# An int8 feed-forward layer behind a projection: last phase reordered, and x added to the result by accumulating DMAs

## The chip, the cores and the metric

The kernel runs on all 8 cores of one Trainium2 chip. Each core works on one of the 8 batches (512 tokens of 2048 features) with its own copy of both weight matrices; nothing is exchanged between cores. The metric is the device time of the slowest core, in microseconds (us). Three runs of the kernel before gave 276.61, 277.48 and 277.54 us, median 277.48. A change of under about 0.5% (1.4 us) can't be told from no change here.

## The reference

```python
def reference(x, itok, cond_weight, lora_A, lora_B_w, ffn_weight):
    # conditioned projection with a low-rank addition, chosen by label
    y = einsum('bsd,od->bso', x, cond_weight)
    low = einsum('bsd,bdr->bsr', x, lora_A[itok])
    y = y + einsum('bsr,or->bso', low, lora_B_w) * 0.5
    # int8 product: both sides quantised per row, symmetric
    w_int8, w_scale = quantise(ffn_weight)     # scale = max|row| / 127
    y_int8, y_scale = quantise(y)
    z = matmul(y_int8, w_int8.T) * y_scale * w_scale.T
    return x + z
```

All tensors are float32. `x` is needed twice: as input of the first product, and at the very end, where it is added to the result.

## The kernel before, in words

It is written engine by engine, with semaphores by hand; the order of each engine's instructions is the order of the code, and no scheduler changes it.

**First product.** The weight `w` comes in 16 blocks k of 128 output features (1088 KB each, `load_w`, SyncE's queue, two raw slots). Float32 accuracy is had from halves: ScalarE finds the block's largest size (`w_sum`, L372), GpSimd takes it over the partitions (`w_over_partitions`, L323), VectorE makes a scale of it (`w_scales`, L532 to L537), ScalarE writes the high half (`w_high`, L377), VectorE the low half (`w_low`, L541). TensorE multiplies with three products per chunk (`products`, L790 to L792), adds the low-rank part (`lora_up`, L800) and leaves `y` by blocks. The work of TensorE comes in units u: blocks 0 to 12 are one unit of 512 tokens each; blocks 13, 14 and 15 are cut in two halves of 256 tokens, first all three blocks for the first half (units 13 to 15), then all three for the second (units 16 to 18). ScalarE takes each unit out of PSUM (`take_y`, L388 and L389), VectorE keeps the largest sizes (`y_largest`, L577).

**The second weight, beside it.** `w2` comes in 16 blocks j of 1 MB (`load_w2`, two raw slots). VectorE takes the largest per row (`w2_largest`, L582), GpSimd over the partitions (`w2_over_partitions`, L328), VectorE makes scale and bytes (`w2_scales`, L588, L590, L594), ScalarE turns bytes into bf16 (`round_w2`, L394). In the loop over k, block j = k - 4 is done in the same turn as block k of the first product. Blocks 12 to 15 of `w2` are left for the time after the loop.

**Quantising y.** When a half of the tokens is complete, TensorE turns the largest sizes (`turn_tops`, L823), VectorE makes scales (`half_scales`, L601 to L610), TensorE spreads the factors (`spread_factors`, L829), VectorE writes bytes (`quantise`, L618), ScalarE bf16 (`y_to_ints`, L400). `turn_tops` and `spread_factors` are put between two chunks of a product that is running.

**Second product.** 16 result tiles n = (q, t) of 128 tokens t by 512 features q (`out_unit`, L844), 16 matmuls each, in four PSUM banks. `out_unit(n)` waits until tile n - 4 + 1 counted from the start has been taken, until the blocks of `w2` of its q are rounded (4, 8, 12 or 16 of them), and until its tokens are quantised. VectorE's `finish(n)` scales the tile into one of 8 `result` slots (L628), then adds `x_again` (L633); SyncE stores it (L298). `x_again`, 4 MB, is loaded in four DMAs of 1 MB that SyncE issues behind all `w2` blocks and behind the last unit of the first product, into the place of `x_halves`.

The order of the code behind the loop, on VectorE (the part in which `x_again` is first used):

```python
            half_scales(1)
            finish(0)
            quantise(2)
            quantise(3)
            finish(1)
            finish(2)
            w2_scales(14)
            finish(3)
            w2_largest(15)
            w2_scales(15)
```

## Time and profile before

| | |
|---|---|
| median of three runs | 277.48 us (276.61 to 277.54) |
| the profiled execution | 276.66 us |
| its slowest core, 5, first to last instruction | 274.9 us |
| the other cores | 266.4 to 273.7 us |
| TensorE busy | 250.2 us (91%) |
| VectorE busy | 218.9 us (80%) |
| ScalarE, GpSimd busy | 144.4 us (53%), 32.1 us (12%) |
| moved by DMA | 47.66 MB, mean 173 GB/s |

The span of the slowest core is 1.76 us shorter than the execution's own time; what lies outside the span is start and end of the program. All times below count from the first instruction of the core that is read. PE is TensorE, DVE VectorE, ACT ScalarE, POOL GpSimd; SPq is the queue of DMA issues of SyncE. In a row of the timeline the first number is the start, the second how long it lasted, and in brackets stands the idle time of the engine before it with what ended it. "PEclk" is the share of the full 2.4 GHz that TensorE's clock was granted.

### The profile page before, as it was taken

To read this page: it belongs to the slowest core of one execution; us is meant where nothing else is said; L and a number is where in the kernel's file an instruction comes from. 1 tells how busy PE (TensorE), PEld (TensorE's weight loads), DVE (VectorE), ACT (ScalarE), POOL (GpSimd) and SP (SyncE) were. 2 spreads that over 40 slices of the span, in tenths; PEclk is the share of its full clock that TensorE was granted. 3 is DMA by queue.
4 is the path that set the end of the run, shared out by engine and by line. 5 is a ranking of instruction groups with operands and counts; after the bars stand their busy time and mean duration, and the time that the engine had idled before them with its cause. 6 is when DMAs were issued, how large, how long until landed. Compare 5 with 4: busy or idle time off the path is not lost.

```text
span 274.9 us, 3210 instructions; the slowest of 8 cores (266.4 to 274.9 us)
## 1 busy us (share of the span) xinstructions
PE 250.2 (91%) x1257; PEld 142.4 (52%) x1257; DVE 218.9 (80%) x251; ACT 144.4 (53%) x150; POOL 32.1 (12%) x39
## 2 busy tenths in 40 slices
PE   0599999999999999999999999777999989599992
PEld 0387778764444444444444448656984434234440
DVE  1464798999999999999999999989899199864442
ACT  2696839467386687678679669443363062200000
POOL 0110000012131311212122131111011000100000
PEclk9999999999999999999999999979999999869998
DMA  6997070792434855855765675044402994042222
GB/s 96 309 320 244 7 289 35 224 306 103 163 141 176 277 196 171 303 173 178 279 212 191 229 241 200 30 153 155 143 12 104 296 355 163 0 152 78 79 76 78
DMA packets 9743, 47.66 MB, mean 173 GB/s; under 512 B 1216, under 2 KB 1216, under 8 KB 5376
## 3 DMA queue, kind: packets, MB, share of 16 engines
q1 hardware_dynamic: 9648, 47.19, 50.8%
q0 software_dynamic: 80, 0.26, 0.3%
q8 instruction: 10, 0.16, 0.2%
q14 instruction: 5, 0.04, 0.1%
HBM read 43.25 MB, written 4.19 MB: 173 GB/s over the span
## 4 chain that ended last, share of the span: by engine, by line
DVE 49%; issue 19%; PE 11%; DMA 8%; ACT 4%; POOL 4%; SPq 3%; POOLq 0%; DVEq 0%
DVE w_part L582 11%; PE bank L844 11%; DVE w_halves L541 11%; DMA w_raw<-w 8%; DVE w_inverse L590 5%; DVE w_bytes L594 4%; POOL w_scale L328 4%; DVE y_tops L577 4%; DVE x_halves L522 3%; DVE x_raw L517 2%; DVE y L618 2%; DVE b_stack L493 2%; ACT x_abs L349 1%; DVE w_scale L588 1%; SPq L261 1%
## 5 line engine op out<-in xcount | busy, mean ns | idle before, releaser
L790 PE MATMUL bank<-x_halves,w_halves 128*128 128x512 f16 (+1 forms) x240 | 81.6, 340 | 4.1 <-DVE w_halves L541 4.1
L791 PE MATMUL bank<-x_halves,w_halves 128*128 128x512 f16 (+1 forms) x240 | 81.5, 339 | 0.0
L792 PE MATMUL bank<-x_halves,w_halves 128*128 128x512 f16 (+1 forms) x240 | 81.4, 339 | 0.0
L844 PE MATMUL bank<-w_ints,y_ints 128*128 128x512 bf16 x256 | 59.0, 393 | 4.0 <-DVE result L628 3.1
L844 PEld LDWEIGHTS bank<-w_ints,y_ints 128*128 128x128 bf16 x256 | 25.5, 101 | 36.3 <-issue 5.2
L394 ACT ACTIVATE w_ints<-w_bytes 128x2048 bf16<-128x2048 int8 x16 | 30.4, 1900 | 25.0 <-DVE w_bytes L594 25.0
L377 ACT ACTIVATE w_halves<-w_raw,w_factor 128x2048 f16<-128x2048 f32 x13 | 26.0, 2001 | 24.8 <-DVE w_factor L537 24.8
L594 DVE TENSOR_TENSOR w_bytes<-w_raw,w_inverse 128x2048 int8<-128x2048 f32 x16 | 36.7, 2292 | 0.6
L582 DVE TENSOR_REDUCE w_part<-w_raw 128x128 f32<-128x2048 f32 x16 | 36.4, 2277 | 0.0
L790 PEld LDWEIGHTS bank<-x_halves,w_halves 128*128 128x128 f16 x240 | 23.7, 99 | 24.3 <-issue 6.9
L792 PEld LDWEIGHTS bank<-x_halves,w_halves 128*128 128x128 f16 x240 | 23.7, 99 | 18.4
L791 PEld LDWEIGHTS bank<-x_halves,w_halves 128*128 128x128 f16 x240 | 23.7, 99 | 17.2
L541 DVE SCALAR_TENSOR_TENSOR w_halves<-w_raw,w_factor,w_halves 128x2048 f16<-128x2048 f32 x13 | 30.5, 2345 | 0.0
L323 POOL PARTITION_ALL_REDUCE w_all<-w_top x13 | 18.2, 1400 | 96.2 <-ACT w_ints L372 53.7
L628 DVE SCALAR_TENSOR_TENSOR result<-bank,y_scale,w_scale 128x512 f32<-128x512 f32 x16 | 12.0, 748 | 15.6 <-PE bank L844 15.6
L372 ACT ACTIVATE w_ints<-w_raw 128x2048 bf16<-128x2048 f32 x11 | 21.0, 1909 | 5.7 <-DMA w_raw<-w 5.7
L328 POOL PARTITION_ALL_REDUCE w_scale<-w_part x16 | 11.4, 711 | 93.8 <-DVE w_part L582 93.8
L730 PE MATMUL bank<-early_high,w_early 128*128 128x512 f32 x32 | 11.0, 463 | 9.8 <-ACT early_high L346 9.7
L633 DVE TENSOR_TENSOR result<-result,x_again 128x512 f32<-128x512 f32 x16 | 11.1, 692 | 6.5 <-DMA x_again<-x 5.9
L590 DVE RECIPROCAL w_inverse<-w_scale 128x128 f32<-128x128 f32 x16 | 15.3, 953 | 0.6
L400 ACT ACTIVATE y_ints<-y 128x1024 bf16<-128x1024 int8 x8 | 8.3, 1055 | 14.0 <-DVE y L618 13.7
L353 ACT ACTIVATE x_halves<-x_raw 128x1024 f16<-128x1024 f32 x8 | 8.4, 1053 | 11.8 <-DVE x_raw L517 11.8
(88 smaller groups left out, 273.1 us busy)
## 6 DMA issues: line engine op xcount, KB each, us to landing
w_raw<-w SPq DMA_DIRECT2D x16, 1024.0 KB, 5.0
w_raw<-w SPq DMA_DIRECT2D x14, 1088.0 KB, 6.3
x_raw<-xt SPq DMA_DIRECT2D x8, 512.0 KB, 11.0
x_again<-x SPq DMA_DIRECT2D x4, 1024.0 KB, 14.1
out<-result SPq DMA_DIRECT2D x16, 256.0 KB, 2.0
w_raw<-w SPq DMA_DIRECT2D x6, 256.0 KB, 8.8
w_raw<-w SPq DMA_DIRECT2D x2, 320.0 KB, 17.4
labels<-label SPq DMA_DIRECT2D x1, 0.5 KB, 8.9
```

Of the source, the lines that this page charges most:

```text
L328: nc.gpsimd.partition_all_reduce(w2_scale[:, j * P:(j + 1) * P], w2_part[:, j % 2, :], P, bass.bass_isa.ReduceOp.max).then_inc(w2_top_read ...
L372: copy(scratch(k), w_block(k).rearrange("p (c n) -> p c n", c=C), ACT.Abs, accum_out=w_top[:, k:k + 1]).then_inc(w_top_ready, 1)
L377: copy(half(k, 0), w_block(k), ACT.Copy, scale=w_factor[:, k:k + 1]).then_inc(w_high_ready, 1)
L394: copy(w2_ints[:, q, :, m * P:(m + 1) * P].rearrange("p (c l) n -> p c l n", l=2), w2_bytes[:, :, :, :].rearrange("p c n l -> p c l n"), A ...
L541: v.scalar_tensor_tensor(out=half(k, 1), in0=w_block(k), scalar=w_factor[:, k:k + 1], in1=half(k, 0), op0=ALU.mult, op1=ALU.subtract).then ...
L582: v.tensor_reduce(w2_part[:, j % 2, :], w2_raw[:, at, :, :, :].rearrange("p c n l -> p n c l"), AX_XY, ALU.max, apply_absolute_value=True) ...
L590: step(v.reciprocal(w2_inverse[:, j % 2, :], scale))
L594: v.tensor_tensor(w2_bytes[:, :, :, :], w2_raw[:, j % RAW_SLOTS, :, :, :], w2_inverse[:, j % 2, :].unsqueeze(1).unsqueeze(3).to_broadcast( ...
L790: mm(bank, wh[:, c, :], x_halves[:, 0, c, cols], start=c == 0, stop=False)
L791: mm(bank, wh[:, c, :], x_halves[:, 1, c, cols], start=False, stop=False)
L792: mm(bank, wl[:, c, :], x_halves[:, 0, c, cols], start=False, stop=False)
L844: last = mm(bank[:, :], y_ints[:, c, t * P:(t + 1) * P], w2_ints[:, q, c, :], start=c == 0, stop=c == C - 1)
```

## The change

1. `x_again`, its four loads and VectorE's addition (L633) are gone. In their place SyncE copies `x` to `out`, DRAM to DRAM, in four DMAs of 1 MB (128 rows t), issued in the loop over k behind `load_w2` at k = 6, 8, 10 and 12. `finish(n)` is then one instruction. The tile goes out from GpSimd's queue by `add_result(n)`, a DMA that adds to what stands in `out`; it waits for the copy of its rows (`x_placed`) and for `o_taken`.
2. In the last two turns of the loop `w2_largest` and `w2_scales` are taken out and put behind both `w_low`; `w2_largest(10)` is now the first of the work on `w2` after `w_low(15)`. `round_w2` moves with it.
3. Behind the loop, `w2_scales(12)` and everything on `w2` blocks 13 to 15 moves behind the last `quantise`, in turns with `finish`.
4. `turn_tops` and `spread_factors` stand at other chunks.

```diff
@@ SyncE
             for k in range(6, NB):
                 load_w(k)
                 load_w2(k - LAG)
-            for j in range(NB - LAG, NB):
-                load_w2(j)
-            sp.wait_ge(y_done, UNITS)
-            for t in range(NT):
-                sp.dma_start(x_again[:, t, :], x[t * P:(t + 1) * P, :]).then_inc(x_again_loaded[t], DMA)
-            for n, (q, t) in enumerate(out_units):
-                sp.wait_ge(result_ready, n + 1)
-                sp.dma_start(out[t * P:(t + 1) * P, q * BANK:(q + 1) * BANK], result[:, n % RESULTS, :]
-                             ).then_inc(result_stored[n % RESULTS], DMA)
...
+                if k % 2 == 0 and k < 6 + 2 * NT:
+                    t = (k - 6) // 2
+                    sp.dma_start(out[t * P:(t + 1) * P, :], x[t * P:(t + 1) * P, :]).then_inc(x_placed[t], DMA)
+            load_w2(12)
...
@@ GpSimd
+            def add_result(n):
+                q, t = out_units[n]
+                pool.wait_ge(x_placed[t], DMA)
+                pool.wait_ge(o_taken, n + 1)
+                nc.gpsimd.dma_start(out[t * P:(t + 1) * P, q * BANK:(q + 1) * BANK], result[:, n % RESULTS, :],
+                                    accum_op=ALU.add).then_inc(result_stored[n % RESULTS], DMA)
...
             for j in range(NB - LAG, NB):
                 w2_over_partitions(j)
+                for n in {12: (), 13: (0, 1), 14: (2, 3, 4), 15: (5, 6)}[j]:
+                    add_result(n)
+            for n in range(7, len(out_units)):
+                add_result(n)
@@ VectorE
-                dve.wait_ge(o_taken, n + 1)
-                dve.wait_ge(x_again_loaded[t], DMA)
-                v.tensor_tensor(result[:, n % RESULTS, :], result[:, n % RESULTS, :], x_again[:, t, cols], ALU.add
-                                ).then_inc(result_ready, 1)
...
+            w_scales(15)
+            w_low(14)
+            b_low(14)
+            y_largest(11)
+            w_low(15)
...
@@ TensorE
-                products(u, {half_done[0]: {6: lambda: turn_tops(0)}, half_done[0] + 1: {6: lambda: spread_factors(0)}}.get(u))
+                products(u, {half_done[0]: {9: lambda: turn_tops(0)}, half_done[0] + 1: {2: lambda: spread_factors(0)}}.get(u))
...
-                out_unit(n, {0: {12: lambda: turn_tops(1)}, 1: {10: lambda: spread_factors(1)}}.get(n))
+                out_unit(n, {0: {12: lambda: turn_tops(1)}, 1: {5: lambda: spread_factors(1)}}.get(n))
```

**First place: VectorE at the end of the loop.** Before, from the low half of block 13 on. `w_halves` is what `w_low` writes, `w2_part` is of `w2_largest`, `w2_bytes` of `w2_scales`, `w_factor` of `w_scales`.

```order
L541 SCALAR_TENSOR_TENSOR w_halves2_67<-w_raw_57,w_factor_87,w_halves2_67 128x2048
L493 SCALAR_TENSOR_TENSOR b_stack_81<-w_raw_57,w_factor_87,b_stack_81 64x128
L577 TENSOR_TENSOR y_tops_80<-abs_ps1,y_tops_80 128x512
L582 TENSOR_REDUCE w2_part_69<-w2_raw_59 128x128
L532 TENSOR_SCALAR w_power_85<-w_all_84 128x1
L535 TENSOR_SCALAR w_unscale_86<-w_power_85 128x1
L537 RECIPROCAL w_factor_87<-w_unscale_86 128x1
L588 TENSOR_SCALAR w2_scale_72<-w2_scale_72 128x128
L590 RECIPROCAL w2_inverse_70<-w2_scale_72 128x128
L594 TENSOR_TENSOR w2_bytes_68<-w2_raw_59,w2_inverse_70 128x2048
L541 SCALAR_TENSOR_TENSOR w_halves0_65<-w_raw_57,w_factor_87,w_halves0_65 128x2048
```

These rows are the turn of k = 14: `w_low(14)` first, `w_low(15)` last, and the whole work on block 10 of `w2` between them. In the changed kernel (its lines are numbered anew):

```order
L606 TENSOR_TENSOR w2_bytes_67<-w2_raw_58,w2_inverse_69 128x2048
L544 TENSOR_SCALAR w_power_84<-w_all_83 128x1
L547 TENSOR_SCALAR w_unscale_85<-w_power_84 128x1
L549 RECIPROCAL w_factor_86<-w_unscale_85 128x1
L553 SCALAR_TENSOR_TENSOR w_halves2_66<-w_raw_56,w_factor_86,w_halves2_66 128x2048
L505 SCALAR_TENSOR_TENSOR b_stack_80<-w_raw_56,w_factor_86,b_stack_80 64x128
L589 TENSOR_TENSOR y_tops_79<-abs_ps1,y_tops_79 128x512
L553 SCALAR_TENSOR_TENSOR w_halves0_64<-w_raw_56,w_factor_86,w_halves0_64 128x2048
L505 SCALAR_TENSOR_TENSOR b_stack_80<-w_raw_56,w_factor_86,b_stack_80 64x128
L589 TENSOR_TENSOR y_tops_79<-abs_ps0,y_tops_79 128x512
L594 TENSOR_REDUCE w2_part_68<-w2_raw_58 128x128
```

The low halves of blocks 14 and 15 now stand two small instructions apart, and the scale of block 15 (`w_scales(15)`) stands ahead of both, where before it stood between them.

**Second place: SyncE's queue in the loop**, at k = 6 and 7 of the changed kernel.

```order
L264 DMA w_raw_56<-w 128x2176
L271 DMA w2_raw_58<-w2 128x2048
L292 DMA out<-x 16x16384
L264 DMA w_raw_56<-w 128x2176
L271 DMA w2_raw_58<-w2 128x2048
```

The copy, 16 rows of 64 KB, stands behind one `w2` block and ahead of the next block of `w`; there are four such places, one in every second turn.

**Third place: GpSimd behind the loop**, changed kernel; the rows `ISA` are the maximum over the partitions of a block of `w2` (10 to 13, then 14, then 15).

```order
L323 ISA w2_scale_71<-w2_part_68 128x128 x4
L330 DMA out<-result_70 128x512 x2
L323 ISA w2_scale_71<-w2_part_68 128x128
L330 DMA out<-result_70 128x512 x3
L323 ISA w2_scale_71<-w2_part_68 128x128
L330 DMA out<-result_70 128x512 x11
```

Before, no DMA stood among them. Now blocks 14 and 15 of `w2` wait on GpSimd behind two and three additions to `out`.

## Rows read from the trace of the kernel before

**Rows 1.** Waits of TensorE, whole span: waiter, what for, us in total, times, longest.

```profile
PE low_ps L823 <- DVE y_tops L577: 1.6, 1, 1.6
PE bank L844 <- ACT y_ints L400: 0.9, 1, 0.9
```

**Rows 2.** Timeline of TensorE from unit 13 on.

```profile
170.97 0.36 PE L800 MATMUL bank<-low_stack,b_stack 128*128 128x256 f32 x1
176.34 0.36 PE L800 MATMUL bank<-low_stack,b_stack 128*128 128x256 f32 x1
180.37 0.37 PE L790 MATMUL bank<-x_halves,w_halves 128*128 128x256 f16 x1 [3.67 <-DVE w_halves L541]
...
239.02 30.72 PE L844 MATMUL bank<-w_ints,y_ints 128*128 128x512 bf16 x128 [3.09 <-DVE result L628]
```

**Rows 3.** TensorE by stretches: length, busy (instructions), PEclk, DMA share, GB/s.

```profile
239.00:245.00 6.00, 5.98 (x15) 0.50 0.40 150
...
180.00:187.00 7.00, 6.63 (x47) 0.76 0.32 130
```

**Rows 4.** Timeline of VectorE: end of the loop, then the last tiles.

```profile
158.00 2.34 DVE L541 SCALAR_TENSOR_TENSOR w_halves<-w_raw,w_factor,w_halves 128x2048 f16<-128x2048 f32 x1
...
167.94 2.35 DVE L541 SCALAR_TENSOR_TENSOR w_halves<-w_raw,w_factor,w_halves 128x2048 f16<-128x2048 f32 x1
...
173.50 0.14 DVE L532 TENSOR_SCALAR w_power<-w_all 128x1 int32<-128x1 int32 x1
...
218.90 0.69 DVE L633 TENSOR_TENSOR result<-result,x_again 128x512 f32<-128x512 f32 x1 [5.93 <-DMA x_again<-x]
...
266.33 0.75 DVE L628 SCALAR_TENSOR_TENSOR result<-bank,y_scale,w_scale 128x512 f32<-128x512 f32 x1 [1.98 <-PE bank L844]
...
269.78 0.75 DVE L628 SCALAR_TENSOR_TENSOR result<-bank,y_scale,w_scale 128x512 f32<-128x512 f32 x1 [1.98 <-PE bank L844]
270.57 0.69 DVE L633 TENSOR_TENSOR result<-result,x_again 128x512 f32<-128x512 f32 x1
```

**Rows 5.** Timeline of ScalarE and GpSimd on core 5: block 15 of `w`.

```profile
167.07 1.91 ACT L372 ACTIVATE w_ints<-w_raw 128x2048 bf16<-128x2048 f32 x1 [0.65 <-DMA w_raw<-w]
...
169.16 1.33 POOL L323 PARTITION_ALL_REDUCE w_all<-w_top  x1 [4.72 <-ACT w_ints L372]
```

**Rows 6.** The same on core 6.

```profile
168.53 1.91 ACT L372 ACTIVATE w_ints<-w_raw 128x2048 bf16<-128x2048 f32 x1 [2.08 <-DMA w_raw<-w]
...
170.63 0.35 POOL L323 PARTITION_ALL_REDUCE w_all<-w_top  x1 [6.14 <-ACT w_ints L372]
```

**Rows 7.** Groups of instructions: form, count, busy us, mean ns, idle before.

```profile
L594 DVE TENSOR_TENSOR w_bytes<-w_raw,w_inverse 128x2048 int8<-128x2048 f32 x16 | 36.7, 2292 | 0.6
L582 DVE TENSOR_REDUCE w_part<-w_raw 128x128 f32<-128x2048 f32 x16 | 36.4, 2277 | 0.0
...
L590 DVE RECIPROCAL w_inverse<-w_scale 128x128 f32<-128x128 f32 x16 | 15.3, 953 | 0.6
...
L618 DVE TENSOR_TENSOR y<-y,spread_ps 128x1024 int8<-128x1024 f32 x8 | 9.2, 1215 | 0.0
```

**Rows 8.** SyncE's queue in one turn of the loop (a block of `w2`, one of `w`).

```profile
158.10 0.33 SPq L273 DMA_DIRECT2D w_raw<-w  x1
160.80 0.33 SPq L266 DMA_DIRECT2D w_raw<-w  x1
```

**Rows 9.** DMA while `x_again` comes, two stretches of core 4, one of core 5.

```profile
210.00:212.00 2.00, 1.00 1.00 422
214.00:220.00 6.00, 1.00 0.96 284
...
214.00:220.00 6.00, 1.00 0.99 279
```

**Rows 10.** The stores (KB each, us to landing), and GpSimd's only DMA.

```profile
out<-result SPq DMA_DIRECT2D x16, 256.0 KB, 2.0
...
13.87 1.30 POOL L318 DMA_INDIRECT a_raw<-lora_a,a_row  x1 [0.31 <-POOL a_row L316]
```

More of the change, by code:

```diff
@@ L115, in build_program @@
         x_abs = at("x_abs", [P, C, T], BF16, at_x + 16 * K)
-        x_again = at("x_again", [P, NT, D], F32, at_x)
         y = at("y", [P, NB, T], F32, at_y)
@@ L168, in build_program @@
         w2_loaded = [sem(f"w2_loaded{s}") for s in range(RAW_SLOTS)]
-        x_again_loaded = [sem(f"x_again_loaded{t}") for t in range(NT)]
+        x_placed = [sem(f"x_placed{t}") for t in range(NT)]
         early_high_ready = sem("early_high_ready")
@@ L338, in _ @@
                 w2_over_partitions(j)
+                for n in {12: (), 13: (0, 1), 14: (2, 3, 4), 15: (5, 6)}[j]:
+                    add_result(n)
+            for n in range(7, len(out_units)):
+                add_result(n)
+            for n in range(RESULTS):
+                pool.wait_ge(result_stored[n], DMA * len(range(n, len(out_units), RESULTS)))
         @block.scalar
@@ L444, in _ @@
                     w_sum(k + 1)
-                round_w2(k - LAG - 1)
+                if k < NB - 2:
+                    round_w2(k - LAG - 1)
+            round_w2(9)
             take_y(13)
             take_y(14)
+            round_w2(10)
+            take_y(15)
+            take_y(16)
             round_w2(11)
-            take_y(15)
-            round_w2(12)
-            take_y(16)
             y_to_ints(0, 0)
@@ L457, in _ @@
             take_y(18)
-            round_w2(13)
             for t in (2, 3):
@@ L461, in _ @@
                 y_to_ints(t, 1)
+            round_w2(12)
+            round_w2(13)
             round_w2(14)
@@ L677, in _ @@
             seen = 0
-            for k in range(LAG, NB):
+            for k in range(LAG, NB - 2):
                 if k > LAG:
@@ L685, in _ @@
                 w2_largest(k - LAG)
-                if k + 1 < NB:
-                    w_scales(k + 1)
+                w_scales(k + 1)
                 w2_scales(k - LAG)
+            w_scales(15)
[3 more added lines that the diff above has]
+            w_low(15)
+            b_low(15)
+            y_largest(12)
+            w2_largest(10)
+            w2_scales(10)
             y_largest(13)
             y_largest(14)
-            w2_largest(12)
+            w2_largest(11)
             y_largest(15)
-            w2_scales(12)
             half_scales(0)
+            w2_scales(11)
             y_largest(16)
-            w2_largest(13)
             quantise(0)
@@ L699, in _ @@
             y_largest(17)
-            w2_scales(13)
+            w2_largest(12)
             y_largest(18)
-            w2_largest(14)
             half_scales(1)
-            finish(0)
             quantise(2)
             quantise(3)
+            finish(0)
             finish(1)
+            w2_scales(12)
+            w2_largest(13)
             finish(2)
+            finish(3)
+            w2_scales(13)
+            finish(4)
+            w2_largest(14)
+            finish(5)
             w2_scales(14)
-            finish(3)
+            finish(6)
             w2_largest(15)
+            finish(7)
             w2_scales(15)
-            for n in range(4, len(out_units)):
+            for n in range(8, len(out_units)):
                 finish(n)
```

6 lines of the change are left out of this document (3 added, 3 removed).

## The prediction

> **What bounds the kernel now.** I read first the waits of TensorE. The page says 91% busy, and the question is what stops it. After the opening only four waits matter, all in the last 100 us: 3.67 us for the low half of block 15 [rows 2], 1.6 us for `y_tops` before the first `turn_tops`, 0.9 us for quantised tokens [rows 1], and 3.09 us for a result tile that VectorE had not yet taken [rows 2]. Then the granted clock by stretches: after the first and the last of these waits TensorE runs partly at 1.2 GHz. Its share is 0.76 over 180 to 187 us, which costs 0.24 x 7 = 1.7 us, and 0.50 over 239 to 245 us, which costs 3.0 us [rows 3]. Together 3.7 + 1.7 + 1.6 + 0.9 + 3.1 + 3.0 = 14.0 us between 171 us and the end. Third, the timeline of VectorE shows why: it stands 5.93 us before `finish(0)` because `x_again` has not landed [rows 4], and `quantise(2)` and everything on `w2` blocks 14 and 15 queue behind it. From 239 us on TensorE runs without a gap and the end is set by it: one tile every 3.45 us (266.33 to 269.78), then L628, L633 (together 1.5 us, to 271.26) and a store to the span's end at 274.9 us [rows 4].
>
> **The reordering.** `finish` no longer waits for `x_again`, so the 5.93 us go, and with them the 3.1 and 0.9 us of TensorE and the slow clock behind (3.0). `y_largest(15)` now stands where `turn_tops(0)`, three chunks later, finds it: the 1.6 go. Are there new late ones? Behind the last `quantise` VectorE has, before block 15 of `w2` is in bytes, 8 `finish` (0.75 each), four `w2_scales` (0.95 + 2.29, and 0.2 for the small one) and three `w2_largest` (2.28) [rows 4, 7]: 6.0 + 13.8 + 6.8 = 26.6 us, behind four `quantise` (4 x 1.2 = 4.9 [rows 7]) and some 5 us for scales, spreading and the last rounding. TensorE needs it for tile 12, 12 x 3.45 = 41.4 us after it began the second product. 36.5 against 41.4: hidden with some 4 to 5 us to spare. Nothing waits there.
>
> At the end of the loop `w_low(14)` no longer starts at 167.94 us but behind `w_scales(15)`. Block 15 of `w` lands at 167.07, ScalarE sums it to 169.1, GpSimd is done at 169.16 + 1.33 = 170.49 [rows 5]; three small instructions follow (173.50 to about 174.05 before, 0.55 us), so `w_low(14)` runs from 171.05 to 173.4. TensorE is through with unit 13 at 171.2 (L800 at 170.97 [rows 2]): a new wait of 2.2 us. `w_low(15)` then ends near 176.8, before unit 14 does (5.37 us a unit, 170.97 to 176.34 [rows 2]), so the 3.67 us wait and the clock after it go. Whether 2.2 us bring a slow clock: 1.6 us did not, 3.09 and 3.67 did [rows 1 to 3]. On core 6 the block lands 1.5 us later and the maximum ends 0.5 us later (170.98 [rows 6]), so its wait is 2.7. I book 1.7 us, as after the old wait; the bounds are 0 and 3.0.
> Sum of this part: 14.0 - 2.2 - 1.7 = 10.1 us gained.
>
> **The addition.** VectorE loses 16 x L633; all but the last lie in its idle time. The last gives 271.26 - 270.53 = 0.7 us. In place of SyncE's store stands GpSimd's DMA. Before, from the end of L633 to the span's end are 3.6 us. Now GpSimd writes the descriptors, 1.30 us by its only DMA [rows 10], against 0.33 us of SyncE [rows 8]; and `out` must be read before it is written. A store takes 2.0 us to land [rows 10]; an addition takes between that and, counting three passes for one, 4 us more; I take 1 us more. Net: 2.0 us lost at the end, bounds 1 and 5. The other fifteen are issued 3.45 us apart or in VectorE's shadow; each has seven tiles' time before its slot is wanted.
>
> **The copy of x.** This is the term that decides. In the loop VectorE is hardly ever idle (one turn is 9.94 us, 158.00 to 167.94 [rows 4]), and every microsecond it loses there shifts `w_low(14)`, for which TensorE already waits; nothing behind gives it back. SyncE's queue is first in, first out: `w2` at 158.10, `w` at 160.80, landed at 167.07 [rows 5, 8]. The copy goes between them. Slack of that landing: VectorE wants the block's scale at 173.50 [rows 4]. ScalarE's sum and the gap behind it take 2.1 us, GpSimd 0.35 where it is not held up (core 6; on core 5 the 1.33 us end with `w_low`, which reads two SBUF operands) [rows 5, 6]. That leaves 173.5 - 167.07 - 2.1 - 0.35 = 4.0 us on core 5 and 2.5 us on core 6. I take 3.3.
>
> How long does 1 MB from DRAM to DRAM hold the queue? No row shows such a copy. Below: the engines move 422 GB/s when a core's neighbour is quiet [rows 9]; if the write is free, 1.05 MB / 422 = 2.5 us, wholly hidden. If read and written bytes share that rate: 2.1 MB / 422 = 5.0 us. Above: at the 280 GB/s that two cores get when both load [rows 9], 7.5 us. I take the middle, 4.9 us, because both sides of this copy are HBM and in every row above only one is: 4.9 - 3.3 = 1.6 us in each of four turns, 6.4 us. The bounds are 0 and 4 x 4.2 = 17 us.
> The Trainium skill ("DMA: Bandwidth & Descriptors", Latency and other measured facts) gives copies between HBM tensors 207 to 214 GB/s per direction; an estimate by that page is 4.9 us for 1.05 MB and the same sum.
>
> **Sum against the profiled execution.** 276.66 - 10.1 - 0.7 + 2.0 + 6.4 = 274.3 us. That execution is the low end of three (median 277.48, 0.8 higher), so I forecast 275.0 us for the median. A difference of less than 0.5%, 1.4 us, can't be told from none; faster means below 276.1, slower above 278.9.
>
> **Rivals.**
> *A: the copy is hidden.* Each turn has some 3 us without any transfer, since two blocks of 2.2 MB take 5 us at 422 GB/s [rows 9] of 9.94 us [rows 4], and a write may not take from the reads. Then the 6.4 us fall away: 268.6 us for the median, 267 if the clock stays up too. Against it: the queue is in order, and 5 us in the queue is more than 3.3.
> *B, the other side: two cores' copies and loads share one memory.* Core 4 moves 422 GB/s, and 284 while core 5 moves 279 [rows 9]: 563 together. In two turns (19.9 us) two cores load 8.7 MB and copy 4.2 MB, both directions counted: 12.9 MB, 23 us at 563 GB/s. The loop would then be bound by memory in four double turns, 3 us each, 12 us or up to the 17 above: 275.0 + 5.6 = 280.6, up to 285. It decides from 1.9 us a copy over slack (278.9). For it: all cores copy in the same turns. Against it: 563 was seen with reads alone, and a delayed core falls out of step with its neighbour.
> The Trainium skill ("DMA: Bandwidth & Descriptors", Specifications) puts a core's part of the memory at about 358 GB/s of 716 for two; by that the 12.9 MB take 18 us of the 19.9 and most of this rival would go; the trace's 563 is lower, so I leave it its chance.
> *C: GpSimd's queue.* The maximum for block 15 of `w2` stands behind three additions. If writing one takes T instead of 1.3 us, block 15 comes late once 3T passes about 10 us, and the last eleven additions run one behind another: from some T = 3 us the end is 11T instead of TensorE's. At T = 4 that is some 10 us more, 285 us. Only the 1.30 us row speaks, against it; but it is an indirect load early in the kernel, and a maximum on GpSimd reads 0.35 or 1.33 us depending on VectorE [rows 5, 6].
> *D: the reordering does not do what it says*, because TensorE still waits (a late `round_w2`, a late `quantise`): half the 10.1 us, 280 us.
>
> **How the numbers follow.** My forecast (1 to 2.6 us a copy) 0.38, spread over 272 to 278.5, three quarters of it below 276.1. A 0.28, all below 271. B 0.23, of which a tenth within 278.9. C 0.06, D 0.05. Faster 0.28 + 0.28 = 0.56; within 0.5% 0.10 + 0.03 = 0.13; slower 0.31. The range: A reaches down to 267, B up to 285; 266.5 to 283 leaves out the upper end of B and part of C, 2 in 10. The likeliest case's own range is 272 to 278.5.
>
> **What would show it.** L633 gone and no wait of VectorE at `finish(0)`. TensorE without a gap from unit 14 to the last tile; if there is one at L844, D holds. A wait of TensorE ahead of unit 14: 2.2 us if the copies are hidden, above 6 if they cost 1.6 us each. VectorE's wait for `w_all` (ahead of L532's place) in the turns of k = 6, 8, 10, 12: none means A, 1.6 us each my forecast, 3 or more B. The copy's time to landing: 5 to 8 us forecast. GpSimd's DMA rows: 1.3 us each; 3 or more is C. From the last `finish` to the end of the span 5.6 us. I am wrong if the loop's turns all stay 9.94 us, or grow by over 3 us.

## The result, and the profile after

| | before | changed |
|---|---|---|
| median (eleven runs each) | 277.34 us | 278.63 us |
| ratio, 95% interval | | 1.0049 (1.0026 to 1.0072) |
| profiled execution | 276.66 us | 278.05 us |
| its slowest core | 5, 274.9 us | 6, 276.2 us |
| TensorE, VectorE busy | 250.2, 218.9 us | 250.1, 208.9 us |
| GpSimd busy | 32.1 us | 39.1 us |
| written to DRAM | 4.19 MB | 8.39 MB |

The forecast was 275.0 us, and faster. The kernel is slower by half a per cent. The time lies inside the range, on the wrong side. Here and below a median counts every execution, while a ratio leaves out those in which the chip was in a slower state, so a ratio can be lower than the medians say.

The page of the changed kernel, slowest core: busy times, the chain that ended last, some groups, some DMA issues.

```profile
PE 250.1 (91%) x1257; PEld 143.2 (52%) x1257; DVE 208.9 (76%) x235; ACT 143.4 (52%) x150; POOL 39.1 (14%) x55
...
HBM read 43.25 MB, written 8.39 MB: 187 GB/s over the span
...
PE 31%; DMA 30%; DVE 14%; ACT 10%; issue 8%; SPq 4%; POOL 2%; POOLq 0%; DVEq 0%
...
L380 ACT ACTIVATE w_ints<-w_raw 128x2048 bf16<-128x2048 f32 x11 | 21.0, 1905 | 29.1 <-DMA w_raw<-w 29.1
...
L330 POOL DMA_DIRECT2D out<-result x16 | 14.3, 1050 | 15.9 <-DVE result L640 15.9
...
w_raw<-w SPq DMA_DIRECT2D x14, 1088.0 KB, 8.4
...
out<-x SPq DMA_DIRECT2D x4, 10.2
```

DMA is 30% of the chain, 8% before: ScalarE stood 29.1 us for blocks of `w`, 5.7 us before. The eight cores:

```profile
core 0: 264.6 us, clock 0.988
core 1: 273.9 us, clock 0.977
core 2: 263.4 us, clock 0.993
core 3: 273.0 us, clock 0.987
core 4: 273.7 us, clock 0.983
core 5: 265.9 us, clock 0.989
core 6: 276.2 us, clock 0.970
core 7: 269.1 us, clock 0.985
```

In each pair (0, 1), (2, 3), (4, 5), (6, 7) one core is quick and one is slow, by 7 to 10 us. The four quick cores are below what the forecast needs (275.0 less 1.8 us); the time is that of the slowest. Nine of the other ten executions show it in every pair, by 3.5 to 11.5 us, with changing winners. The pairs themselves aren't new: in the kernel before they lie 3.7 to 7.9 us apart in the profiled execution (0.0 to 7.5 in others). Part of that arises behind the loop, where VectorE waits for `x_again` 2.9 to 3.7 us on the quick cores and 5.6 to 6.3 on the others. So a pair that lies apart says little of the copies; the turns of the loop say more.

The chain of core 6, in order of time (start, us, what), from the first copy on:

```profile
79.52 2.35 DVE w_halves L553
82.32 15.12 DMA w_raw<-w
...
107.16 12.09 DMA w_raw<-w
...
128.95 12.16 DMA w_raw<-w
...
150.82 10.72 DMA w_raw<-w
```

In four turns a block of `w` comes 10.7 to 15.1 us after its issue; on the same core of the kernel before it was 6.8 to 7.7. The issues of SyncE around the first of them, and what VectorE sees of it:

```profile
79.63 0.33 SPq L271 DMA_DIRECT2D w_raw<-w  x1
80.01 0.64 SPq L292 DMA_DIRECT2D out<-x  x1
82.32 0.33 SPq L264 DMA_DIRECT2D w_raw<-w  x1
89.57 0.33 SPq L271 DMA_DIRECT2D w_raw<-w  x1
```

```profile
89.46 2.35 DVE L553 SCALAR_TENSOR_TENSOR w_halves<-w_raw,w_factor,w_halves 128x2048 f16<-128x2048 f32 x1
...
99.95 0.15 DVE L544 TENSOR_SCALAR w_power<-w_all 128x1 int32<-128x1 int32 x1 [4.84 <-POOL w_all L318]
...
104.34 2.35 DVE L553 SCALAR_TENSOR_TENSOR w_halves<-w_raw,w_factor,w_halves 128x2048 f16<-128x2048 f32 x1 [0.17 <-ACT w_halves L385]
...
168.44 2.35 DVE L553 SCALAR_TENSOR_TENSOR w_halves<-w_raw,w_factor,w_halves 128x2048 f16<-128x2048 f32 x1 [0.17 <-ACT w_halves L385]
```

L271 is a block of `w2`, L292 the copy, L264 the block of `w`. The turn that was 9.94 us before [rows 4] is 104.34 - 89.46 = 14.9 us. From here on I measure every kernel by one number, the **loss in the loop**: from the start of `w_low(6)` to that of `w_low(13)` less seven turns of 9.94 us. For core 6 it is 168.44 - 89.46 - 69.6 = 9.4 us. On all cores of the kernel before it is 0.0. (`w_low(6)` is the row at 89.46, the loss of a copy at k shows in the turn that ends with `w_low(k + 1)`.)

The rows also give the **slack**, the time by which a block of `w` may be late before VectorE stands for it. VectorE's waits for `w_all` are 4.84, 1.81, 1.88 and 0.44 us where `w` landed 15.12, 12.09, 12.16 and 10.72 us after its issue: each time the difference is 10.28. The waits of cores 0, 1, 3 and 4 give the same 10.3 us. In the loop a block of `w` that lands within 10.28 us of its issue costs nothing, and every microsecond more is lost.

### The profile page after: what moved, and what is told of

Its sections match the earlier page's. It is cut to its first block, busy times and chain, and to the rows that moved or that the text cites. A ratio compares the mean times of both kernels' runs of the same rounds, so it can differ in the third digit from the quotient of the medians.

```text
span 276.2 us, 3194 instructions; the slowest of 8 cores (263.4 to 276.2 us)
## 1 busy us (share of the span) xinstructions
PE 250.1 (91%) x1257; PEld 143.2 (52%) x1257; DVE 208.9 (76%) x235; ACT 143.4 (52%) x150; POOL 39.1 (14%) x55
## 3 DMA queue, kind: packets, MB, share of 16 engines
q0 software_dynamic: 2384, 4.46, 12.9%
HBM read 43.25 MB, written 8.39 MB: 187 GB/s over the span
## 4 chain that ended last, share of the span: by engine, by line
PE 31%; DMA 30%; DVE 14%; ACT 10%; issue 8%; SPq 4%; POOL 2%; POOLq 0%; DVEq 0%
DMA w_raw<-w 24%; PE bank L866 20%; DMA x_raw<-xt 6%; DVE w_halves L553 4%; PE bank L812 4%; PE bank L813 3%; PE bank L814 3%; ACT w_halves L385 3%; ACT w_ints L402 3%; DVE x_halves L534 3%; DVE x_raw L529 2%; SPq L259 2%; SPq L254 1%; POOL w_all L318 1%; SPq L279 1%
## 5 line engine op out<-in xcount | busy, mean ns | idle before, releaser
L812 PE MATMUL bank<-x_halves,w_halves 128*128 128x512 f16 (+1 forms) x240 | 83.2, 347 | 7.8 <-DVE w_halves L553 7.8
L813 PE MATMUL bank<-x_halves,w_halves 128*128 128x512 f16 (+1 forms) x240 | 83.1, 346 | 0.0
L814 PE MATMUL bank<-x_halves,w_halves 128*128 128x512 f16 (+1 forms) x240 | 82.9, 345 | 0.0
L866 PE MATMUL bank<-w_ints,y_ints 128*128 128x512 bf16 x256 | 55.8, 379 | 0.0
L866 PEld LDWEIGHTS bank<-w_ints,y_ints 128*128 128x128 bf16 x256 | 25.0, 98 | 29.6
L812 PEld LDWEIGHTS bank<-x_halves,w_halves 128*128 128x128 f16 x240 | 24.1, 100 | 29.1 <-issue 12.2
L380 ACT ACTIVATE w_ints<-w_raw 128x2048 bf16<-128x2048 f32 x11 | 21.0, 1905 | 29.1 <-DMA w_raw<-w 29.1
L814 PEld LDWEIGHTS bank<-x_halves,w_halves 128*128 128x128 f16 x240 | 24.1, 101 | 19.3 <-issue 1.4
L813 PEld LDWEIGHTS bank<-x_halves,w_halves 128*128 128x128 f16 x240 | 24.1, 100 | 18.0 <-issue 1.1
L385 ACT ACTIVATE w_halves<-w_raw,w_factor 128x2048 f16<-128x2048 f32 x13 | 26.0, 1999 | 10.4 <-DVE w_factor L549 10.4
L318 POOL PARTITION_ALL_REDUCE w_all<-w_top x13 | 10.2, 787 | 123.3 <-ACT w_ints L380 84.8
L330 POOL DMA_DIRECT2D out<-result x16 | 14.3, 1050 | 15.9 <-DVE result L640 15.9
L396 ACT ACTIVATE abs_ps<-bank,w_unscale 128x512 f32<-128x512 f32 (+1 forms) x16 | 9.1, 566 | 13.2 <-PE bank L822 13.2
L484 DVE TENSOR_TENSOR early_low<-x_raw,early_high 128x1024 fp32r<-128x1024 f32 x8 | 9.8, 1226 | 7.4 <-ACT early_high L354 7.3
## 6 DMA issues: line engine op xcount, KB each, us to landing
w_raw<-w SPq DMA_DIRECT2D x2, 320.0 KB, 15.1
```

The source lines that it names most:

```text
L330: nc.gpsimd.dma_start(out[t * P:(t + 1) * P, q * BANK:(q + 1) * BANK], result[:, n % RESULTS, :], accum_op=ALU.add).then_inc(result_stored ...
L380: copy(scratch(k), w_block(k).rearrange("p (c n) -> p c n", c=C), ACT.Abs, accum_out=w_top[:, k:k + 1]).then_inc(w_top_ready, 1)
L385: copy(half(k, 0), w_block(k), ACT.Copy, scale=w_factor[:, k:k + 1]).then_inc(w_high_ready, 1)
L812: mm(bank, wh[:, c, :], x_halves[:, 0, c, cols], start=c == 0, stop=False)
L813: mm(bank, wh[:, c, :], x_halves[:, 1, c, cols], start=False, stop=False)
L814: mm(bank, wl[:, c, :], x_halves[:, 0, c, cols], start=False, stop=False)
```

## The experiments

All ratios are to the kernel before, timed on the same chip. The last column is the loss in the loop of the best and the worst core of the profiled run.

| run | median us | ratio (95%) | loss, us |
|---|---|---|---|
| changed | 278.63 | 1.0049 (1.0026 to 1.0072) | 0.0 to 9.4 |
| e1, no copies | 267.96 | 0.9664 (0.9630 to 0.9699) | 0.0 |
| e2, late copies | 268.92 | 0.9705 (0.9674 to 0.9737) | 0.0 |
| e3, reordering only | 267.64 | 0.9662 (0.9621 to 0.9704) | 0.0 |
| e4, before with copies | 284.78 | 1.0273 (1.0223 to 1.0322) | 0.0 to 9.5 |
| e5, copies behind w | 270.99 | 0.9819 (0.9737 to 0.9900) | 0.8 to 2.5 |
| e6, half copies | 272.47 | 0.9855 (0.9788 to 0.9922) | 0.0 to 1.3 |
| e7, writes only | 271.84 | 0.9751 (0.9680 to 0.9822) | 0.0 to 3.9 |
| e8, reads only | 272.81 | 0.9840 (0.9767 to 0.9913) | 0.0 to 4.5 |
| e9, other queue | 270.64 | 0.9785 (0.9749 to 0.9822) | 0.0 to 2.7 |
| e10, small pieces | 279.77 | 1.0116 (1.0067 to 1.0165) | 1.2 to 10.4 |
| e11, halves behind w | 268.18 | 0.9708 (0.9677 to 0.9740) | 0.0 |
| e12, late, SyncE waits | 267.83 | 0.9671 (0.9633 to 0.9710) | 0.0 |

### Which part costs: e1 to e4

**e1, no copies.**

```diff
-                if k % 2 == 0 and k < 6 + 2 * NT:
-                    t = (k - 6) // 2
-                    sp.dma_start(out[t * P:(t + 1) * P, :], x[t * P:(t + 1) * P, :]).then_inc(x_placed[t], DMA)
...
-                pool.wait_ge(x_placed[t], DMA)
```

> The changed kernel without the four copies of x and without the waits for them; x is therefore not in the result, which is what is left out. Theory 1 (the loss sits in the loop: copies delay the blocks of w queued behind them): on core 6 of the changed kernel the turns of k = 6, 8, 10, 12 took 14.8, 11.8, 11.9 and 10.4 us instead of 9.94, together 9.2 us; without copies all turns are 9.94 us again and the time is 278.6 - 9.2 = about 269 us, 3% under before. Rival (the loss sits behind the loop, in GpSimd's additions): the time stays above 275 us. If 269 is met, the reordering alone has gained what was forecast for it.

Measured 267.96 us: the four copies cost 278.63 - 267.96 = 10.7 us. Everything else in the change together gained 276.84 (the kernel before in that comparison) - 267.96 = 8.9 us; the forecast's sum for it was 10.1 + 0.7 - 2.0 = 8.8.

**e2, the same copies, behind the loop.**

```diff
+            for t in range(2):
+                sp.dma_start(out[t * P:(t + 1) * P, :], x[t * P:(t + 1) * P, :]).then_inc(x_placed[t], DMA)
             load_w2(12)
             load_w2(13)
+            for t in range(2, NT):
+                sp.dma_start(out[t * P:(t + 1) * P, :], x[t * P:(t + 1) * P, :]).then_inc(x_placed[t], DMA)
             load_w2(14)
```

> The same four copies, issued behind the loop: two behind w2 block 11, two behind w2 block 13, where the DMA engines stood idle for 10 to 20 us. Theory 1: nothing that is waited for is queued behind them, so the time is that of the kernel without copies, 269 us (268 to 271). Rival (a copy slows everything by the memory it moves, wherever it stands): over 272 us.

268.92 us, within the expectation. There a copy takes longer to land than in the changed kernel (two stand one behind the other; 13.8 to 16.2 us on the slowest core, against 9.7 to 14.0), and it costs next to nothing: the interval reaches down to e1's. Long is not dear.

**e3, the reordering alone** (`x_again`, L633 and SyncE's stores kept).

```diff
             load_w2(13)
+            sp.wait_ge(y_done, UNITS)
+            for t in range(NT):
+                sp.dma_start(x_again[:, t, :], x[t * P:(t + 1) * P, :]).then_inc(x_again_loaded[t], DMA)
...
             load_w2(14)
+            for n in (0, 1, 2, 3):
+                store(n)
             load_w2(15)
...
+                dve.wait_ge(x_again_loaded[t], DMA)
+                v.tensor_tensor(result[:, n % RESULTS, :], result[:, n % RESULTS, :], x_again[:, t, cols], ALU.add
+                                ).then_inc(result_ready, 1)
```

> The reordering alone: x_again is loaded as before, VectorE adds it (L633 comes back, 16 x 0.7 us), SyncE stores; no copy and no addition by DMA. If the reordering carries the gain, about 268 us: as without copies, plus 0.7 us for the last addition, minus the longer end of GpSimd's DMA and its drain (2.2 us more than SyncE's store). Rival (x_again's landing holds finish(0) here too, since it can only be loaded when the first product is done, and lands 10 to 16 us later): VectorE stands before finish(0), at least 3 us, and the time is 271 us or more.

267.64 us, 9.2 below the kernel before. The other half of the change, `x` by copies and accumulating DMAs, brings nothing even where there are no copies at all (e1) or late ones (e2). The waits of TensorE that are left (line, us in total, times, longest):

```profile
PE bank L815 <- DVE w_halves L552: 2.0, 2, 1.2
...
PE bank L869 <- DVE result L639: 1.5, 1, 1.5
...
PE low_ps L848 <- DVE y_tops L588: 0.2, 1, 0.2
```

Of the 5.93 us for `x_again` [rows 4] no wait is left. Two changes can have done that, and the run doesn't separate them. VectorE's new order puts all of `quantise` ahead of `finish(0)`. But e3 also puts the four loads ahead of blocks 14 and 15 of `w2` in SyncE's queue, where the kernel before has them behind, so it is not the order of VectorE and TensorE alone. The first load's issue before and in e3, and e3's first addition:

```profile
208.96 3.38 SPq L295 DMA_DIRECT2D x_again<-x  x4
```

```profile
201.91 3.13 SPq L295 DMA_DIRECT2D x_again<-x  x4
...
212.66 0.69 DVE L644 TENSOR_TENSOR result<-result,x_again 128x512 f32<-128x512 f32 x1
```

The first product ends at 206.0 us before and at 201.9 in e3, so the loads go out 3 us sooner behind it. Estimate from these rows: with the old distance from the end of the first product to the landing (218.9 - 206.0 = 12.9 us) `x_again` would be there at 214.8, some 2 us too late even for the new `finish(0)`.

**e4, the kernel before with the copies in its loop.**

```diff
                 load_w2(k - LAG)
+                if k % 2 == 0 and k < 6 + 2 * NT:
+                    t = (k - 6) // 2
+                    sp.dma_start(out[t * P:(t + 1) * P, :], x[t * P:(t + 1) * P, :]).then_inc(x_placed[t], DMA)
```

> The kernel before with the four copies added at the same places in its loop and nothing else (x is still loaded and added, and the stores overwrite what was copied). Theory 1: it loses what the copies cost, about 9 us on the slowest core: 286 us, 3.3% slower. Rival (the copies cost time only together with the new order, whose w_low(14) waits for block 15 of w): under 281 us.

284.78 us. The four copies alone make 2.7% (2.2 to 3.2), some 7.6 us, with no reordering and no accumulating DMA. With the new order they cost 10.7; the loss in the loop is the same (9.5 us here, 9.4 there), and where the other 3 us arise no run shows. The pairs lie 11 to 13 us apart (cores 2 and 3, 4 and 5), where they lie up to 7.9 apart without copies; of that the loop has 5.2 against 0.0 us (cores 2 and 3) and 9.5 against 1.8 (4 and 5):

```profile
core 2: 279.0 us, clock 0.987
core 3: 267.7 us, clock 0.992
core 4: 282.7 us, clock 0.970
core 5: 269.9 us, clock 0.994
```

### Why the copies cost: e5 to e11

Two theories were left. Either the copy's bytes beside the neighbouring core's are the cost (rival B), or it is what stands behind the copy in SyncE's queue. In the loop SyncE issues `w2`, `w` 2.7 us later, and then nothing for 7.25 us (79.63, 82.32, 89.57 above). The change puts the copy into the short gap, ahead of `w`.

**e5, one line higher:** the copy behind `w`, at the start of the long gap.

```diff
                 load_w(k)
+                if k % 2 == 0 and k < 6 + 2 * NT:
+                    sp.dma_start(out[t * P:(t + 1) * P, :], x[t * P:(t + 1) * P, :]).then_inc(x_placed[t], DMA)
                 load_w2(k - LAG)
-                if k % 2 == 0 and k < 6 + 2 * NT:
-                    sp.dma_start(out[t * P:(t + 1) * P, :], x[t * P:(t + 1) * P, :]).then_inc(x_placed[t], DMA)
```

> The changed kernel with each copy issued directly behind the load of the block of w and ahead of the block of w2; computes the reference. Theory 1, the memory that two neighbouring cores share: the same bytes move in the same turns, so one core of each pair still comes 8 to 10 us late and the time stays at 276 to 279. Rival, the in-order queue: only what stands behind the copy in SyncE's queue is held up; now that is w2 and the w block of the next turn some 7 us later, so the w block is no longer late and the time falls to 268 to 270.

270.99 us: near the rival's 268 to 270, far from the 276 to 279 of shared memory. The same bytes in the same turns, and the ratio falls from 1.0049 to 0.9819. No core loses more than 2.5 us, and the cores of a pair lie 1.3 to 2.1 us apart (265.5 to 269.2 us). The issues on its slowest core, 2, and from its chain the longest way of a block of `w`:

```profile
91.12 0.33 SPq L264 DMA_DIRECT2D w_raw<-w  x1
91.50 0.52 SPq L290 DMA_DIRECT2D out<-x  x1
98.37 0.33 SPq L271 DMA_DIRECT2D w_raw<-w  x1
101.07 0.33 SPq L264 DMA_DIRECT2D w_raw<-w  x1
```

```profile
101.07 11.72 DMA w_raw<-w
```

The copy has 9.6 us until the next `w` (91.50 to 101.07), where it had 2.3 (80.01 to 82.32). The copies of this core land after 14.9 us (median) and yet cost a quarter of what core 6 of the changed kernel paid.

**e6, eight half copies ahead of `w`**, one in each turn.

```diff
-                if k % 2 == 0 and k < 6 + 2 * NT:
+                if k < 6 + 2 * NT:
+                    t, h = divmod(k - 6, 2)
+                    rows = slice(t * P + h * P // 2, t * P + (h + 1) * P // 2)
+                    sp.dma_start(out[rows, :], x[rows, :]).then_inc(x_placed[t], DMA)
...
-                pool.wait_ge(x_placed[t], DMA)
+                pool.wait_ge(x_placed[t], 2 * DMA)
```

> The changed kernel with eight copies of 64 rows (512 KB), one in each turn k = 6 to 13, in place of four of 128 rows; computes the reference. Theory 1, bytes over the shared memory decide: the total is the same, 274 to 279. Rival, the length of what stands ahead of w in the queue decides: half a copy holds it 1.2 us alone and 2 to 2.6 us beside a neighbour's copy, under the 2.5 to 4.0 us of slack of the block, so 268 to 271.

272.47 us, 1.5 above the rival's range and 1.5 below that of bytes alone, so neither was met. By the ratios, 0.9855 against 0.9664 without copies, eight halves cost 5.3 us, about half of what four wholes cost. The worst core loses 1.3 us in the loop, but that profile is of the shortest of the five executions (270.76 us), and the longer ones have no trace. The cost isn't proportional to the bytes, as a slack that is first used up would have it; how much of the 5.3 us lies in the loop is open.

**e7 and e8, half of a copy's traffic each:** a store of 1 MB from SBUF to `out`, or a load of 1 MB of `x` into SBUF. The waits that come with them guard the buffers.

```diff
-                    sp.dma_start(out[t * P:(t + 1) * P, :], x[t * P:(t + 1) * P, :]).then_inc(x_placed[t], DMA)
+                    if t == 0:
+                        sp.wait_ge(x_low_ready, PIECES)
+                    sp.dma_start(out[t * P:(t + 1) * P, :], x_halves[:, 0, 0:8, :].rearrange("p c n -> p (c n)").bitcast(F32)
+                                 ).then_inc(x_placed[t], DMA)
```

```diff
-                    sp.dma_start(out[t * P:(t + 1) * P, :], x[t * P:(t + 1) * P, :]).then_inc(x_placed[t], DMA)
+                    if t == 0:
+                        sp.wait_ge(x_low_ready, PIECES)
+                    else:
+                        sp.wait_ge(x_placed[t - 1], DMA)
+                    sp.dma_start(y[:, 12:16, :].rearrange("p c n -> p (c n)"), x[t * P:(t + 1) * P, :]
+                                 ).then_inc(x_placed[t], DMA)
...
+                    if u == 12:
+                        act.wait_ge(x_placed[3], DMA)
```

> The changed kernel with each copy replaced by a store of 1 MB from SBUF (a part of the halves of x, no meaning) to the same rows of out, at the same place in the queue: the write of the copy without its read; the output is not x plus the result. Theory 1 with all bytes alike: half of the copy's memory traffic, so half of the loss or less, 270 to 274. If the writes are what holds the neighbour's reads up: 276 to 279. If writes cost nothing: 268.

> The changed kernel with each copy replaced by a load of the same 1 MB of x into SBUF (a part of y that is not in use yet), at the same place in the queue: the read of the copy without its write; x is not in the output. Theory 1 with all bytes alike: 270 to 274, as with writes alone. If writes are what holds up: 268 to 269. If the reads alone explain it: 276 to 279.

271.84 and 272.81 us, both within 270 to 274. By the ratios (0.9751 and 0.9840, against 0.9664 in e1) the writes alone cost 2.4 of the 10.7 us and the reads alone 4.9, but the two intervals overlap, so it isn't settled whether a read is dearer than a write. The losses in the loop are up to 3.9 and 4.5 us; the trace of e7 is of the second longest of its five executions (274.28 us), so its 3.9 is rather the upper end. Neither direction explains the whole.

**e9, the copies on ScalarE's queue**, 6.6 us ahead of the next `w` (83.36 to 89.98 us on core 6).

```diff
...
+                if k % 2 == 0 and 6 <= k < 6 + 2 * NT:
+                    t = (k - 6) // 2
+                    nc.scalar.dma_start(out[t * P:(t + 1) * P, :], x[t * P:(t + 1) * P, :]).then_inc(x_placed[t], DMA)
```

> The changed kernel with the four copies issued by ScalarE instead of SyncE, behind its work on the small rows of block k (k = 6, 8, 10, 12), some 4 to 5 us ahead of the next block of w; computes the reference. Theory 1, order in the queue: the block of w no longer stands behind the copy but shares the DMA engines with it; the worst sharing doubles the 2.5 us of its own transfer for as long as the copy lasts, so 269 to 272. Rival, the copy's traffic beside the neighbour's is the cost wherever it comes from: 275 to 279.

270.64 us, as theory 1 had it; the worst core loses 2.7 us. Two things changed at once here, the queue and the moment, so it supports the order of the queue less cleanly than e5 does. A third came with them: behind each of ScalarE's copies SyncE's issue of `w` took 1.16 to 3.04 us on core 6 and 2.72 to 4.69 on core 2, where it is 0.33 otherwise. What it adds is that sharing the engines with `w` is no help over a good place in the same queue (e5, e11).

**e10, small pieces:** the copy at its old place, in rows of 4 KB.

```diff
-                    sp.dma_start(out[t * P:(t + 1) * P, :], x[t * P:(t + 1) * P, :]).then_inc(x_placed[t], DMA)
+                    for h in range(2):
+                        cols = slice(h * D // 2, (h + 1) * D // 2)
+                        sp.dma_start(out[t * P:(t + 1) * P, cols], x[t * P:(t + 1) * P, cols]).then_inc(x_placed[t], DMA)
...
-                pool.wait_ge(x_placed[t], DMA)
+                pool.wait_ge(x_placed[t], 2 * DMA)
```

> The changed kernel with each copy cut into rows of 4 KB (two DMAs of 512 KB over half of the columns each) at the same place in SyncE's queue, in place of 16 pieces of 64 KB; computes the reference. Theory 1, order in the queue and bytes decide, the size of a piece does not: 276 to 280, with one core of each pair late. Rival, 64 KB pieces keep the engines from the neighbour's 8 KB pieces: 272 or less.

279.77 us, with the pairs as in the changed kernel (cores 0 and 1: 277.4 and 270.4 us; 6 and 7: 263.9 and 272.2) and losses of 8.7 to 10.4 us on their slow cores. The 64 KB pieces aren't the reason.

**e11, half copies behind `w`**: e5 and e6 together.

```diff
                 load_w(k)
+                if k < 6 + 2 * NT:
+                    t, h = divmod(k - 6, 2)
+                    rows = slice(t * P + h * P // 2, t * P + (h + 1) * P // 2)
+                    sp.dma_start(out[rows, :], x[rows, :]).then_inc(x_placed[t], DMA)
                 load_w2(k - LAG)
...
-                pool.wait_ge(x_placed[t], DMA)
+                pool.wait_ge(x_placed[t], 2 * DMA)
```

> The changed kernel with eight copies of 64 rows (512 KB), one in each turn k = 6 to 13, each directly behind the load of the block of w; computes the reference. Theory 1, what counts is what is queued between the block of w2 and the block of w, 2.7 us apart, and not what is queued in the 7.2 us behind w: 268 to 270, better than whole copies behind w (270.99) and than halves ahead of w (272.47). Rival, bytes alone: 271 to 273.

268.18 us and a loss of 0.0 us on every core: all 4 MB are copied in the loop, within the same eight turns, and no turn is longer than without. The interval of its ratio (0.9677 to 0.9740) overlaps that of e1 (0.9630 to 0.9699). VectorE on its slowest core, `w_low(6)` and `w_low(13)`, 69.59 us apart, and the only wait that is left for a block's scale, the one behind the loop that e1 has too:

```profile
87.98 2.35 DVE L553 SCALAR_TENSOR_TENSOR w_halves<-w_raw,w_factor,w_halves 128x2048 f16<-128x2048 f32 x1
...
157.57 2.34 DVE L553 SCALAR_TENSOR_TENSOR w_halves<-w_raw,w_factor,w_halves 128x2048 f16<-128x2048 f32 x1
```

```profile
DVE w_power L544 <- POOL w_all L318: 3.2, 1, 3.2
```

**What this settles.** Neither theory alone stands. The memory has room for the copies (e11), so rival B as I put it, a loop bound by memory, is refuted. The order in the queue decides whether a copy is felt. But order alone can't explain the slow cores either: a copy's 64 KB pieces take 2.42 us each at the least (16 at a time, one on each DMA engine), which is inside the slack of 2.5 to 4.0 us. On the quick cores it was (losses 0.0 to 1.8 us): on core 2 `w` landed 9.0 to 10.1 us after its issue, inside the 10.28. On the late cores of the changed kernel `w2`, copy and `w` all ran longer: 15.12 us for the first `w` of core 6, though its copy's pieces took 4.3 us in the middle, and 12.09 for the second, whose pieces took 2.42. The copies of the changed kernel, issue to landing, least, median and most, on core 2 and on core 6:

```profile
DMA to landing us min/median/max: 7.2/9.2/9.8
...
DMA to landing us min/median/max: 9.7/10.2/14.0
```

So the price is a product: the copy stands ahead of the one transfer of the turn with little slack, and (this half is inferred) two cores that do so at the same time leave one of them over it. In each pair the core whose first copy comes earlier after its own start is the quick one (core 7 at 78.6 us, core 6 at 80.0). Another difference between the two is there without any copy: in the kernel before, the first packet of a block of `w2` moves 0.9 to 1.2 us after its issue on cores 0, 3, 4, 5 and 7 and 1.7 to 2.5 us after it on cores 1, 2 and 6, so some cores have a microsecond less slack from the start. In the changed kernel's first such turn it is 0.9 to 1.3 us on the quick core of each pair and 2.2 to 2.7 on the slow one. That the two cores share something is inferred from the pairs; no run here stopped the copies of one core alone, and the traces of two cores have no common clock.

### The tail: e12

**e12**, e2 with the last waits moved from GpSimd to SyncE.

```diff
+            for n in range(RESULTS):
+                sp.wait_ge(result_stored[n], DMA * len(range(n, len(out_units), RESULTS)))
...
-            for n in range(RESULTS):
-                pool.wait_ge(result_stored[n], DMA * len(range(n, len(out_units), RESULTS)))
```

> The changed kernel with the four copies behind the loop (two ahead of block 12 of w2 and two ahead of block 14), as in the run with late copies (268.92), and the final waits for the additions on SyncE in place of GpSimd; computes the reference. Theory 1, GpSimd's closing drain (1.45 us) starts only when its last wait is over, and now runs beside the last addition: 267.5. Rival, the drain itself waits for the queue's last addition: 268.9, nothing gained.

267.83 us against 268.92; the two intervals overlap, so the times don't settle it. The traces do, in part. GpSimd's closing drain in the changed kernel and in e12 (duration in ns, then its start):

```profile
L94 POOLq DRAIN  x1: 1452/1452/1452, 274.5 to 274.5; - x1
```

```profile
L94 POOLq DRAIN  x1: 4873/4873/4873, 261.0 to 261.0; - x1
```

It now starts beside the last addition, but lasts until 0.7 us behind its landing. From the last `finish` (259.73 + 0.75) to the end of the span (266.1) are 5.6 us, where e2 and the changed kernel have 6.6: 1.0 us gained of the 1.45.

e3 and e12 have the lowest ratios of the kernels that compute the whole result, 3.3 to 3.4% below the kernel before; they can't be told apart, nor from e2 and e11, whose intervals overlap theirs.

## Why the prediction was wrong, step by step

**The copy of x: wrong, and it alone turned the sign.** The step read "how long does 1 MB hold the queue", took 4.9 us, subtracted 3.3 us of slack and booked 1.6 us four times, 6.4 us. Measured: 10.7 us. The path was right: SyncE's queue in order, the copy ahead of `w`, the slack of that block. The slack was about right too: `w` may land 10.28 us after its issue, and in the kernel before it landed after 5.8 to 7.7 us on cores 5 and 6 in these turns, which leaves 2.6 to 4.5 us. The step that failed is the length, one value for every core and turn. Undisturbed, a piece takes 2.42 us, not 4.9, and the copy is hidden, as on core 2. On the slowest core `w` came 15.1 us after its issue instead of 7.0, that is 8.1 us later, then 4.9, 5.4 and 3.4 us later. (The middle of the bounds 2.5 and 7.5 is 5.0, not 4.9, which changes nothing.) Length and slack belong to a core, and the slowest of eight counts. The losses of core 6 are 4.9, 1.9, 2.0 and 0.5 us in four turns, together 9.4, on core 2 0.0; the forecast said 1.6 everywhere. The Trainium skill ("DMA: Bandwidth & Descriptors", Latency and other measured facts) has 207 and 214 GB/s per direction for copies between HBM tensors of tiles of 128 rows of 16 KiB whose rows lie 512 KiB, and 4 MiB and 4 KiB, apart. The copies here are contiguous: 64 KB in 2.42 us on each of 16 engines is 433 GB/s, so this trace doesn't bear the figure out for a copy left alone.

**Rival B** had, as far as the pairs show, the right actors, two cores at once, and a total of 280.6 us that is near. Its mechanism was wrong: e11 moves the same bytes within the same eight turns at no loss. My argument against it, that a delayed core falls out of step, fits what core 6 shows, a first loss of 4.9 us and later ones of 1.9, 2.0 and 0.5; no run tests it.

**Rival A**, the copy hidden: 268.6 us. As put, ahead of `w`, it came on core 2 alone. Its time is what e11 measured, 268.18, with half copies in the other gap. My rows showed both gaps (158.10 and 160.80 against a turn of 9.94 [rows 4, 8]); I used only the short one.

**The reordering: right, nearly to the size.** Forecast 10.1 us; e3, which also moves the loads of `x_again` forward, measured 9.2. On core 6 of the changed kernel TensorE no longer waits for `y_tops` or quantised tokens, and VectorE not for `x_again`; `finish` follows `quantise` at once:

```profile
218.38 4.62 DVE L630 TENSOR_TENSOR y<-y,spread_ps 128x1024 int8<-128x1024 f32 x4 [1.17 <-PE spread_ps L851]
222.91 1.41 DVE L640 SCALAR_TENSOR_TENSOR result<-bank,y_scale,w_scale 128x512 f32<-128x512 f32 x2
```

Block 15 of `w2` was in time, as computed: L866 has 256 matmuls without a wait on the page. The new wait ahead of unit 14 came: forecast 2.2 to 2.7 us if the copies are hidden; measured 1.16 in e3, 3.02 in e1, and 3.88 on core 6 of the changed kernel:

```profile
182.78 0.37 PE L812 MATMUL bank<-x_halves,w_halves 128*128 128x256 f16 x1 [3.88 <-DVE w_halves L553]
```

What the clock does behind it (length, busy, PEclk, DMA share, GB/s), core 6 of the changed kernel and core 5 of e3:

```profile
182.80:190.00 7.20, 7.20 (x44) 0.65 0.00 0
```

```profile
173.80:180.00 6.20, 6.17 (x57) 1.00 0.00 0
```

After 3.88 us it costs 0.35 x 7.2 = 2.5 us, after 1.16 us nothing; I had booked 1.7. Rival D, half of the gain missing, didn't happen. On core 0 of e1, without copies, the wait of 3.02 us is followed by a share of 0.56 over 6.6 us, 2.9 us.

**The rows for "what would show it".** I had said that 6 us and more ahead of unit 14 would mark copies at 1.6 us each. That test was badly made: VectorE's losses in earlier turns shift TensorE too, and show there as other waits (7.8 us in all, three times, in the changed kernel). The wait for `w_all` was the good one: 4.84, 1.81, 1.88 and 0.44 us on core 6, none on core 2 inside the loop. The last sign that I had named, a turn that grows by over 3 us, was there too: 4.9 us in core 6's first.

**The addition: right in kind, 1.0 us short.** Last `finish`, last DMA issue of GpSimd:

```profile
268.88 0.75 DVE L640 SCALAR_TENSOR_TENSOR result<-bank,y_scale,w_scale 128x512 f32<-128x512 f32 x1 [2.70 <-PE bank L866]
...
270.18 0.86 POOL L330 DMA_DIRECT2D out<-result  x1 [2.59 <-DVE result L640]
```

From 269.63 to 276.2 us are 6.6 us, forecast 5.6, before 3.6. The addition landed 4.1 us after its issue began (at 274.3); 1.30 and 3.0, together 4.3, were forecast. What was not in the sum is the drain of 1.45 us behind it. The 0.7 us for L633 came. Rival C (GpSimd's queue) didn't happen: 1.05 us an issue on the page.

**Sum of the misses:** copy 10.7 - 6.4 = +4.3 us; everything else 8.9 against 8.8 gained, -0.1, in which the longer tail stands against gains I can't itemise: that this part came out so near is in part luck. 275.0 + 4.3 - 0.1 = 279.2; measured 278.63. The 0.6 us left are the two bases, 277.48 under the forecast and 276.84 under the 8.9; since 8.9 and 10.7 are both counted from e1, nothing else can be left.

## What to carry to other kernels

Before a transfer is added to a queue, list the issue times of one turn and ask of each gap what stands behind it: the same four megabytes cost 10.7 us ahead of the block with some 3 us of slack and 3 to 4 us one line higher; in halves there they cost nothing in the loop, and the time (268.18 us) is near that without copies (267.96). Price the transfer on the worst core with its neighbour doing the same, not on a mean; if losing the slack turns the sign of the sum, halve the transfer or move it. And a large edit with two ideas is worth trying as two: the reordering (e3) gave the whole gain.

## What the runs showed of the hardware

- The 64 KB pieces of an HBM to HBM copy took 2.42 us each at the least, one on each of 16 engines: some 433 GB/s read and as much written. In the changed kernel the longest took 5.2.
- Two neighbouring cores that issue such copies in the same turns didn't share the harm: one lost 5.7 to 9.4 us over four copies, its neighbour 0.0 to 1.8.
- From SyncE's issue of a block of `w2` to its first packet it took 0.9 to 1.2 us on five cores of the kernel before and 1.7 to 2.5 us on three, in every turn from 78 to 160 us.
- SyncE's issue of a block of `w` took 1.16 to 4.69 us on cores 2 and 6 of e9 when ScalarE had issued a copy 6.6 us earlier, and 0.33 us in the other turns.
- GpSimd's drain at the end of the program took 1.45 us when it began after the last accumulating DMA had landed, and 4.87 us, up to 0.7 us behind the landing, when it began before.
- Accumulating DMAs of 256 KB landed 6.5 us after their issue began in the median of core 6, at the least 4.0 (3.4 on core 4), against a median of 2.0 us for SyncE's plain stores [rows 10].
